# Row norms turned by DMA, one more norm between feed-forward units, and a softmax moved ahead of a value projection

## The chip, the cores and the metric

The kernel runs on one core of a Trainium2 chip. Its time is that of one launch in device microseconds. The engines are TensorE (PE), VectorE (DVE), ScalarE (ACT) and GpSimd (POOL); SyncE (SP) issues all DMAs of this kernel. The profile is one execution on that core.

## What is computed

A decoder layer on 32 x 64 tokens of width 512, cut to what matters here:

```python
x = x + autocorrelation(layernorm(x))
x = x + cross_attention(layernorm(x), ctx, mask, bias, Wq, Wk, Wv, Wo)
x = x + ffn(layernorm(x))

def cross_attention(h, ctx, ...):
    q, k, v = h @ Wq, ctx @ Wk, ctx @ Wv
    p = softmax(q @ k.T / sqrt(128) + bias, masked)
    return (p @ v) @ Wo

def ffn(h):
    return (silu(h @ Wg) * (h @ Wu)) @ Wd
```

There are 32 heads of width 128; Wg, Wu and Wd (512 x 1376 and back) come as 4-bit numbers.

## The kernel before

The 2048 tokens are 16 tiles of 128 rows, in four chunks of four tiles. The residual stream lies in `x1`, one row a partition. Matmuls need the normalised rows with features on partitions, as `xT`. Every f32 operand is split into two f16 halves, high and low, and a product is three matmuls (`PASSES`); so each split is an ACT pass for the high half and a DVE or POOL pass for the low one.

Three blocks follow each other, with all engines waiting for each other between them: the mixing (autocorrelation, whose end also writes `xT` for the attention), `attention_phase` and `ffn_phase`. The order on each engine is the order of the code.

**Attention.** A step (i, c) is a pair of heads i (16 pairs) and a chunk c (4 chunks). In `step` PE projects queries and keys of the step after, takes `heads` (probabilities times values) of this step, projects the values of the step after, takes its `score`, and then this step's `output` projection. Each `project` fills the two banks of `proj_ps`; ACT (`proj_hi`) and DVE (`proj_lo`) empty them. DVE runs the softmax (`softmax_top`, `softmax_end`) with ACT's exponentials, and the probabilities are transposed by SP: `turn_probs`, L746 to L747, two DMA transposes a step, which `heads` waits for. The four tiles of an output share the two banks of `out_ps`, so tile t + 2 waits until DVE's `add_rows` has added tile t to `x1`.

**Norms.** `RowNorm` (L1161) normalises the four tiles of a chunk: DVE's `statistics`, `aggregate`, `root` (a reciprocal square root in steps) and `normalise`, ACT's `hi` (L1219), POOL's or DVE's `lo` (L1223). PE's `turn` (L1234) then transposes 16 blocks of each half into two PSUM banks, and `out_act` (L1243) and `out_dve` (L1247) copy them to `xT`. There are five of them. `tail` takes the last two tiles for the attention itself: the mixing block leaves it over, and the attention's prologue does it; its columns of `xT` are read by step (0, 2) for the first time. `norms[0]` to `norms[2]` are the feed-forward's norms of chunks 0 to 2, made in the last pair of heads (i = 15) as each chunk becomes final; all three are turned in step (15, 3), where nothing is left to project. The fifth is made within the feed-forward.

**Feed-forward.** 44 units: unit n is chunk n // 11 and block n % 11 of 128 inner features. In a unit PE takes 8 groups of two matmuls (L1417) into four banks, and four `down` of three matmuls (L1432) for unit n - 2: 28 matmuls of 128x512. ACT and DVE empty the banks (`group_out`, L1467 and L1520). POOL adds the gate's parts (L1560), ACT takes the sigmoid, POOL multiplies (L1565), DVE multiplies by the up part (`product`, L1526), ACT and POOL split the result (L1479, L1569). When a chunk's 11 units are through, ACT copies its four output tiles out and DVE's `add_down` (L1530) adds one of them in each of units 13 to 16, 24 to 27 and 35 to 38. The fourth chunk's norm is spread over the first units: statistics in units 0 to 3, aggregate in 4, root in 4 to 6, normalise in 7 and 8 (two tiles each), the split in 9. It is turned at the head of units 16 and 18 (`TURNS`), through two of the four banks. Unit 33 is the first that reads it.

SP's queue in this block loads the down weights and then stores the output tiles in order, each once DVE has added it.

## Time and profile before

| | |
|---|---|
| median of 3 runs | 2006.18 us (2004.49 to 2006.76) |
| the profiled execution | 2011.41 us, its span 2009.4 us |
| TensorE's granted clock, mean | 0.99 |
| PE, DVE, ACT, POOL busy | 1934.5, 1352.8, 743.9, 355.8 us |
| DMA transposes by SP | 128 |

Times in rows are microseconds from the span's start. In a row of the timeline stand the start, the length, the engine, the line, the operation, what it writes and reads, and how many instructions are merged; in brackets the idle time before it and what ended it. The attention runs from about 226 to 1717, the feed-forward from there to the end.

### The profile page before, as it was taken

The page shows a single profiled execution, that of the slowest core. Times are in us where ns is not written, and L with a number is a line of the kernel's source. Part 1 is how long each engine was busy: PE and PEld are TensorE (multiplying, and loading weights), DVE is VectorE, ACT ScalarE, POOL GpSimd, SP SyncE. Part 2 cuts the span into 40 slices and gives each one's busy share as a digit, 9 for nine tenths or more (in the row PEclk, how much of TensorE's full clock was granted, in tenths as well). Part 3 has the DMA queues.
Part 4 walks back from the last instruction along what each step waited for, and adds up shares of the span by engine and source line. Part 5 has one row for each costly group of instructions (what it writes and reads, how often), then busy time and mean ns, then how long its engine had stood idle before and what let it go on. Part 6 is the DMA issues. An engine that isn't in the chain of part 4 may idle for free. (4 is left out here: it accounts for less than half of the span.)

```text
span 2009.4 us, 38694 instructions
## 1 busy us (share of the span) xinstructions
PE 1934.5 (96%) x16624; PEld 1096.8 (55%) x16624; DVE 1352.8 (67%) x2466; ACT 743.9 (37%) x1195; POOL 355.8 (18%) x253
## 2 busy tenths in 40 slices
PE   5899799999999999999999999999999998899998
PEld 4666455565555655556555565555655555334443
DVE  4888656666666666666666666765666658787776
ACT  4677323233232323333232323232332323455554
POOL 2333200000000001000010000010000001465665
PEclk8999899999999999999999999999999999999999
DMA  4000221321212121322212121212212110100000
GB/s 157 22 22 12 71 69 28 89 64 48 77 44 73 39 73 43 87 65 55 72 45 78 39 72 42 75 37 59 64 26 66 27 22 12 58 1 22 22 11 32
DMA packets 190475, 101.52 MB, mean 51 GB/s; under 512 B 144736, under 2 KB 176224, under 8 KB 190048
## 3 DMA queue, kind: packets, MB, share of 16 engines
q1 hardware_dynamic: 190304, 99.05, 18.1%
q8 instruction: 131, 2.15, 0.4%
q14 instruction: 40, 0.33, 0.1%
HBM read 75.16 MB, written 7.08 MB: 41 GB/s over the span
## 5 line engine op out<-in xcount | busy, mean ns | idle before, releaser
L94 PE MATMUL out_ps<-wo_split,headsT 128*128 128x512 f16 x1536 | 350.7, 380 | 1.0 <-DVE x L1072 1.0
L94 PE MATMUL proj_ps<-cT,wk_split 128*128 128x512 f16 x1536 | 343.7, 380 | 4.7 <-DVE qT L1024 4.7
L94 PE MATMUL proj_ps<-xT,wq_split 128*128 128x512 f16 x1536 | 343.3, 380 | 4.2 <-DVE wq_split L1016 3.7
L94 PE MATMUL proj_ps<-wv_split,cT 128*128 128x256 f16 x3072 | 346.5, 273 | 0.0
L94 PEld LDWEIGHTS proj_ps<-wv_split,cT 128*128 128x128 f16 x3072 | 295.4, 98 | 36.6
L809 POOL TENSOR_TENSOR bias<-bias,mask 128x512 f32<-128x512 f32 x64 | 84.5, 1321 | 1044.0 <-DMA bias<-in_fside_Bx32xSxS 1044.0
L94 PEld LDWEIGHTS proj_ps<-cT,wk_split 128*128 128x128 f16 x1536 | 150.5, 98 | 187.9 <-issue 5.3
L94 PEld LDWEIGHTS proj_ps<-xT,wq_split 128*128 128x128 f16 x1536 | 150.5, 98 | 186.4 <-DVE wq_split L1016 4.2
L94 PEld LDWEIGHTS out_ps<-wo_split,headsT 128*128 128x128 f16 x1536 | 139.7, 98 | 183.1 <-DVE x L1072 43.3
L1024 DVE SCALAR_TENSOR_TENSOR kT<-proj_ps,kT 128x512 f16<-128x512 f32 x128 | 88.5, 692 | 195.8 <-ACT kT L938 195.8
L1520 DVE SCALAR_TENSOR_TENSOR part<-group_ps,gu_scale,part 128x512 f32<-128x512 f32 x220 | 160.4, 747 | 65.5 <-PE group_ps L1417 30.4
L1024 DVE SCALAR_TENSOR_TENSOR v<-proj_ps,v 128x512 f16<-128x512 f32 x128 | 88.5, 692 | 166.7 <-ACT v L938 166.7
L1417 PE MATMUL group_ps<-xT,gu_int 128*128 128x512 f16 x704 | 182.8, 381 | 9.6 <-DVE part L1520 5.1
L1024 DVE SCALAR_TENSOR_TENSOR qT<-proj_ps,qT 128x512 f16<-128x512 f32 x128 | 88.3, 691 | 123.2 <-ACT qT L938 123.0
L1072 DVE SCALAR_TENSOR_TENSOR x<-out_ps,x 128x512 f32<-128x512 f32 x256 | 169.4, 683 | 0.0
L938 ACT ACTIVATE kT<-proj_ps 128x512 f16<-128x512 f32 x128 | 76.4, 597 | 243.1 <-PE proj_ps L94 243.1
L938 ACT ACTIVATE v<-proj_ps 128x512 f16<-128x512 f32 x128 | 76.4, 597 | 224.8 <-PE proj_ps L94 224.8
L1432 PE MATMUL down_ps<-wd_split,inner 128*128 128x512 f16 x528 | 143.7, 384 | 4.3 <-POOL inner L1569 2.5
L938 ACT ACTIVATE qT<-proj_ps 128x512 f16<-128x512 f32 x128 | 76.3, 597 | 168.6 <-PE proj_ps L94 168.3
L1417 PEld LDWEIGHTS group_ps<-xT,gu_int 128*128 128x128 f16 x704 | 66.5, 98 | 100.3 <-DVE part L1520 16.9
L944 ACT ACTIVATE exps<-scores 128x512 f32<-128x512 f32 x64 | 40.4, 631 | 207.5 <-DVE scores L1041 207.5
L949 ACT ACTIVATE probs<-exps 128x512 f16<-128x512 f32 x64 | 40.3, 630 | 162.0 <-DVE exps L1054 162.0
(151 smaller groups left out, 2174.6 us busy)
## 6 DMA issues: line engine op xcount, KB each, us to landing
bias<-in_fside_Bx32xSxS SPq DMA_DIRECT2D x64, 256.0 KB, 3.0
room<-in_L_xattn_Wq SPq DMA_DIRECT2D x16, 512.0 KB, 4.0
room<-in_L_xattn_Wk SPq DMA_DIRECT2D x16, 512.0 KB, 5.0
room<-in_L_xattn_Wv SPq DMA_DIRECT2D x16, 512.0 KB, 6.0
room<-in_L_xattn_Wo SPq DMA_DIRECT2D x16, 512.0 KB, 6.7
gu_raw<-in_gu_q SPq DMA_DIRECT2D x11, 512.0 KB, 4.4
out<-x SPq DMA_DIRECT2D x16, 256.0 KB, 2.0
x<-in_x SPq DMA_DIRECT2D x1, 3072.0 KB, 17.2
```

The source lines that it names most:

```text
L94: mm = eng.matmul(out, lhs(a, k), rhs(b, k), start=(first and n == 0 and m == 0), stop=(last and n == end and m == len(PASSES) - 1))
L809: pool.tensor_tensor(rows, rows, mask[:, c * NG:(c + 1) * NG, :], ALU.add).then_inc(s_biasmask, 1)
L938: act.activation(proj_target(w, c, h, 0), proj_ps[:, h, :], ACT.Copy, scale=proj_scale(w)).then_inc(s_proj_hi, 1)
L944: act.activation(e[:, :, :], s[:, :, :], ACT.Exp).then_inc(s_exp, 1)
L949: act.activation(ps[:, c % 2, 0, :, :], e[:, :, :], ACT.Copy).then_inc(s_prob_hi, 1)
L1024: dve.scalar_tensor_tensor(proj_target(w, c, h, 1), proj_ps[:, h, :], proj_scale(w), proj_target(w, c, h, 0), ALU.mult, ALU.subtract).then ...
L1072: dve.scalar_tensor_tensor(rows, out_ps[:, t % 2, :], 2.0 ** -(SH_V + SH_W), rows, ALU.mult, ALU.add).then_inc(s_added, 1)
L1417: mm = pe.matmul(group_ps[:, at % BANKS, :], g.gu_int[:, j, b, :], xT[:, a, b % KT, c * CH:(c + 1) * CH], start=(a == 0), stop=(a == 1))
L1432: mm = pe.matmul(down_ps[:, t, :], inner[:, n % RING, a, t * P:(t + 1) * P], wd[:, j, b, :], start=(j == 0 and m == 0), stop=(j == NT - 1 ...
L1520: dve.scalar_tensor_tensor(held(n, b), group_tile(b), scale(n, b), held(n, b), ALU.mult, ALU.add).then_inc(s_dve_out, 1)
```

## The change

1. `RowNorm.turn` moves from PE to SP: for each half and tile one DMA transpose of 128x512 straight into `xT`. PE's transposes and the copies of ACT and DVE go, for all five norms; who needs the rows waits with `wait_turned`.
2. Only chunks 0 and 1 have their norm in the attention. Chunk 0's is turned on SP behind the probabilities of step (15, 2), chunk 1's behind those of step (15, 3), and SP waits for the latter before the block ends.
3. Chunks 2 and 3 have theirs in the feed-forward, from unit 0 and unit 17 on. SP turns chunk 2's behind the weight loads, chunk 3's between the fourth and the fifth store. PE waits for the turned rows at units 0, 11, 22 and 33.
4. In step (15, 2) the scores of (15, 3) come ahead of its value projection, and with them the softmax.

```diff
-        norms = [RowNorm(g, c + 1, c * TT, TT, norm_small, norm_xn, norm_xs[c], norm_banks) for c in range(NCH - 1)]
+        norms = [RowNorm(g, c + 1, c * TT, TT, norm_small, norm_xn, norm_xs[c]) for c in range(NCH - 2)]
...
+        def last_turn(i, c):
+            return i == NP - 1 and c == NCH - 2
...
                 turn_probs(i, c)
+                if i == NP - 1 and c > 1:
+                    norms[c - 2].turn(sp)
...
-            pairs(sp, step_and_unpack, lambda: None)
+            pairs(sp, step_and_unpack, lambda: tail.turn(sp))
+            norms[1].wait_turned(sp)
...
                 heads(i, c)
-                if more:
+                if more and last_turn(i, c):
+                    score(*after(i, c))
+                    project(2, *after(i, c))
+                elif more:
                     project(2, *after(i, c))
                     score(*after(i, c))
-                else:
-                    turn_norm(norms[1])
                 output(i, c)
-                if not more:
-                    turn_norm(norms[2])
...
                 heads_lo(i, c)
...
+                if more and last_turn(i, c):
+                    softmax_top(*after(i, c))
+                    softmax_end(*after(i, c))
+                    prob_lo(*after(i, c))
+                    proj_lo(2, *after(i, c))
+                    add_rows(i, c, (0, 1))
+                    dve.wait_ge(g.n_lo, norm.index)
+                    norm.normalise(dve)
+                    add_rows(i, c, (2, 3))
+                    return
...
-    def turn(self, pe, a):
+    def turn(self, sp):
         g = self.g
...
+        for a in range(2):
+            sp.wait_ge((g.n_hi, g.n_lo)[a], self.index + 1)
+            for t in range(self.tiles):
+                at = (self.tile + t) * P
+                sp.dma_start_transpose(g.xT[:, a, :, at:at + P], self.xs[:, a, t, :]).then_inc(g.n_turned[self.index], 16)
...
-        norm = RowNorm(g, NCH, (NCH - 1) * TT, TT, norm_small, norm_xn, norm_xs, norm_banks)
+        norms = [RowNorm(g, c + 1, c * TT, TT, norm_small, norm_xn, norm_xs) for c in (NCH - 2, NCH - 1)]
+        STARTS = (0, NT + 6)
...
+            norms[0].turn(sp)
             for t in range(NCH * TT):
+                if t == TT:
+                    norms[1].turn(sp)
                 sp.wait_ge(s_sum, t + 1)
...
-                if n in TURNS:
-                    pe.wait_ge(s_dve_out, 5 * n - 2)
-                    norm.turn(pe, TURNS.index(n))
-                    down(n - 2, 0)
...
+                if n % NT == 0:
+                    pe.wait_ge(g.n_turned[n // NT + 1], 16 * 2 * TT)
```

PE's stream from the key projection of (15, 3) to the feed-forward, before (`oT_ps` are heads, `out_ps` an output, `room` and `norm_xs` hold the split norms):

```order
L94 MATMUL proj_ps<-cT,wk_split 128x512 x24
L94 MATMUL oT_ps<-probsT,v 128x64 x48
L94 MATMUL proj_ps<-wv_split,cT 128x256 x48
L94 MATMUL score_ps<-kT,qT 64x64 x48
L94 MATMUL out_ps<-wo_split,headsT 128x512 x24
L1234 MATMUL proj_ps<-ident,room 128x128 x32
L94 MATMUL oT_ps<-probsT,v 128x64 x48
L1234 MATMUL proj_ps<-ident,room 128x128 x32
L94 MATMUL out_ps<-wo_split,headsT 128x512 x24
L1234 MATMUL proj_ps<-ident,norm_xs 128x128 x32
L653 UNCONDITIONAL_BRANCH
L1404 UNCONDITIONAL_BRANCH
```

and now:

```order
L94 MATMUL proj_ps<-cT,wk_split 128x512 x24
L94 MATMUL oT_ps<-probsT,v 128x64 x48
L94 MATMUL score_ps<-kT,qT 64x64 x48
L94 MATMUL proj_ps<-wv_split,cT 128x256 x48
L94 MATMUL out_ps<-wo_split,headsT 128x512 x24
L94 MATMUL oT_ps<-probsT,v 128x64 x48
L94 MATMUL out_ps<-wo_split,headsT 128x512 x24
L653 UNCONDITIONAL_BRANCH
L1363 UNCONDITIONAL_BRANCH
```

The 96 transposes are gone, and the scores stand ahead of the value projection.

DVE's stream in step (15, 2), from the heads' low halves on, before:

```order
L1065 SCALAR_TENSOR_TENSOR headsT<-oT_ps,headsT 128x8x64 x2
L1024 SCALAR_TENSOR_TENSOR v<-proj_ps,v 128x512 x2
L1031 SCALAR_TENSOR_TENSOR scores<-score_ps,bias 128x512
L1035 TENSOR_REDUCE row<-scores 128x8
L1038 TENSOR_SCALAR row<-row 128x8
L1072 SCALAR_TENSOR_TENSOR x<-out_ps,x 128x512
L1041 TENSOR_TENSOR scores<-scores,row 128x512
L1072 SCALAR_TENSOR_TENSOR x<-out_ps,x 128x512
L1212 TENSOR_SCALAR norm_xn<-x,norm_mean_var,norm_rstd 128x512 x4
L1047 TENSOR_REDUCE row<-exps 128x8
L1050 TENSOR_SCALAR row<-row 128x8
L1052 RECIPROCAL row<-row 128x8
```

and now:

```order
L1045 SCALAR_TENSOR_TENSOR headsT<-oT_ps,headsT 128x8x64 x2
L1011 SCALAR_TENSOR_TENSOR scores<-score_ps,bias 128x512
L1015 TENSOR_REDUCE row<-scores 128x8
L1018 TENSOR_SCALAR row<-row 128x8
L1021 TENSOR_TENSOR scores<-scores,row 128x512
L1027 TENSOR_REDUCE row<-exps 128x8
L1030 TENSOR_SCALAR row<-row 128x8
L1032 RECIPROCAL row<-row 128x8
L1034 TENSOR_TENSOR exps<-exps,row 128x512
L1039 TENSOR_TENSOR probs<-exps,probs 128x512
L1004 SCALAR_TENSOR_TENSOR v<-proj_ps,v 128x512 x2
L1052 SCALAR_TENSOR_TENSOR x<-out_ps,x 128x512 x2
```

Value's low halves and the added rows (`x<-out_ps,x`) moved behind the whole softmax, and normalise with them.

SP's stream from step (15, 1) to the end, before:

```order
L752 DMA bias<-in_fside_Bx32xSxS_0 128x8x64
L747 DMA_TRANSPOSE probsT<-probs 128x4x128 x6
L653 UNCONDITIONAL_BRANCH
L1393 UNCONDITIONAL_BRANCH
L1397 DMA wd_split<-wd_kept 128x1024 x11
```

and now:

```order
L754 DMA bias<-in_fside_Bx32xSxS_0 128x8x64
L749 DMA_TRANSPOSE probsT<-probs 128x4x128 x4
L1201 DMA_TRANSPOSE xT<-room 128x4x128 x8
L749 DMA_TRANSPOSE probsT<-probs 128x4x128 x2
L1201 DMA_TRANSPOSE xT<-room 128x4x128 x8
L653 UNCONDITIONAL_BRANCH
L1349 UNCONDITIONAL_BRANCH
L1353 DMA wd_split<-wd_kept 128x1024 x11
L1201 DMA_TRANSPOSE xT<-room 128x4x128 x8
L1360 DMA out<-x 128x512 x4
L1201 DMA_TRANSPOSE xT<-room 128x4x128 x8
L1360 DMA out<-x 128x512 x12
```

Four times eight transposes are added, two of these groups ahead of the weight loads and one between stores; four more stand in the prologue.

DVE's stream in units 23 to 25 now, from the last steps of the root on:

```order
L1473 SCALAR_TENSOR_TENSOR part<-group_ps,gu_scale,part 128x512 x3
L1479 TENSOR_TENSOR inn<-inn,part 128x512
L1473 SCALAR_TENSOR_TENSOR part<-group_ps,gu_scale,part 128x512 x2
L1181 TENSOR_SCALAR room<-x,norm_mean_var,norm_rstd 128x512 x2
L1483 TENSOR_TENSOR x<-x,half 128x512
L1473 SCALAR_TENSOR_TENSOR part<-group_ps,gu_scale,part 128x512 x3
L1479 TENSOR_TENSOR inn<-inn,part 128x512
L1473 SCALAR_TENSOR_TENSOR part<-group_ps,gu_scale,part 128x512 x2
L1181 TENSOR_SCALAR room<-x,norm_mean_var,norm_rstd 128x512 x2
L1483 TENSOR_TENSOR x<-x,half 128x512
L1473 SCALAR_TENSOR_TENSOR part<-group_ps,gu_scale,part 128x512 x3
```

The norm's instructions stand between the groups; before, units 24 and 25 held only the additions (`x<-x,half`).

## Rows read from the trace of the kernel before

**Rows 1.** The page's table of engines: busy us, share of the span, instructions.

```profile
PE 1934.5 (96%) x16624; PEld 1096.8 (55%) x16624; DVE 1352.8 (67%) x2466; ACT 743.9 (37%) x1195; POOL 355.8 (18%) x253
```

**Rows 2.** Timeline, steps (15, 2) and (15, 3) and the feed-forward's start.

```profile
1684.45 1.29 DVE L1065 SCALAR_TENSOR_TENSOR headsT<-oT_ps,headsT 128x512 f16<-128x512 f32 x2
1687.01 0.69 DVE L1024 SCALAR_TENSOR_TENSOR v<-proj_ps,v 128x512 f16<-128x512 f32 x1 [0.67 <-ACT v L938]
1690.93 1.91 DVE L1212 TENSOR_SCALAR norm_xn<-x,norm_mean_var,norm_rstd 128x512 f32<-128x512 f32 x4
1694.52 1.28 DVE L1072 SCALAR_TENSOR_TENSOR x<-out_ps,x 128x512 f32<-128x512 f32 x2
1695.17 1.89 ACT L1219 ACTIVATE room<-norm_xn 128x2048 f16<-128x2048 f32 x1
1697.14 4.07 POOL L1223 TENSOR_TENSOR room<-norm_xn,room 128x2048 f16<-128x2048 f32 x1 [19.50 <-ACT room L1219]
1704.47 2.75 PE L94 MATMUL out_ps<-wo_split,headsT 128*128 128x512 f16 x12
1716.15 0.69 DVE L1247 COPY xT<-proj_ps 128x1024 f16<-128x1024 f16 x1 [0.72 <-PE proj_ps L1234]
1717.13 5.09 SPq L1397 DMA_DIRECT2D wd_split<-wd_kept  x11
1717.17 4.48 PE L1417 MATMUL group_ps<-xT,gu_int 128*128 128x512 f16 x20 [1.05 <-PEq L653]
```

**Rows 3.** Timeline, the attention's prologue.

```profile
244.86 0.61 PE L1234 MATMUL out_ps<-ident,norm_xs 128*128 128x128 f16 x8
245.31 5.40 PE L94 MATMUL proj_ps<-wv_split,cT 128*128 128x256 f16 x48
251.99 0.41 DVE L1247 COPY xT<-out_ps 128x512 f16<-128x512 f16 x1
252.32 0.68 DVE L1031 SCALAR_TENSOR_TENSOR scores<-score_ps,bias 128x512 f32<-128x512 f32 x1
252.50 5.34 PE L94 MATMUL proj_ps<-xT,wq_split 128*128 128x512 f16 x24 [0.46 <-issue]
257.23 0.63 ACT L949 ACTIVATE probs<-exps 128x512 f16<-128x512 f32 x1 [1.92 <-DVE exps L1054]
```

**Rows 4.** Windows: stretch, us; PE, PEld, DVE, ACT, POOL busy; clock, DMA, GB/s.

```profile
1739.35:1796.02 56.67, 52.27 (x225) 21.11 (x224) 46.19 (x70) 26.23 (x41) 32.18 (x25) 0.97 0.00 0
1750.42:1753.83 3.41, 3.41 (x10) 1.19 (x9) 1.97 (x4) 1.14 (x2) 1.92 (x2) 0.50 0.00 0
1809.04:1843.98 34.94, 32.49 (x173) 15.20 (x172) 26.22 (x38) 17.24 (x27) 20.40 (x16) 1.00 0.08 30
1843.98:1886.28 42.30, 42.30 (x197) 19.11 (x196) 30.64 (x43) 23.33 (x39) 25.47 (x22) 1.00 0.02 7
1886.28:1905.08 18.80, 18.60 (x86) 7.97 (x85) 15.52 (x22) 8.98 (x15) 12.18 (x9) 1.00 0.11 43
```

**Rows 5.** Timeline of two key projections behind a wait, and one window.

```profile
238.00 7.03 PE L94 MATMUL proj_ps<-cT,wk_split 128*128 128x512 f16 x24 [2.52 <-DVE qT L1024]
259.45 5.35 PE L94 MATMUL proj_ps<-cT,wk_split 128*128 128x512 f16 x24 [1.61 <-DVE qT L1024]
238.30:241.70 3.40, 3.40 (x10) 1.19 (x9) 2.19 (x4) 1.06 (x1) 1.17 (x1) 0.50 0.02 5
```

**Rows 6.** Line L747 of SP, ns min/median/max; its landing, us.

```profile
L747 SPq DMA_TRANSPOSE probsT<-probs x128: 1191/1252/1467, 257.9 to 1696.6; - x128
DMA to landing us min/median/max: 2.4/2.5/4.1
```

**Rows 7.** Timeline of DVE in units 7, 10 and 25.

```profile
1767.29 2.01 DVE L1212 TENSOR_SCALAR room<-x,norm_mean_var,norm_rstd 128x512 f32<-128x512 f32 x2
1784.42 3.99 DVE L1526 TENSOR_TENSOR inn<-inn,part 128x512 f32<-128x512 f32 x1
1885.55 1.21 DVE L1530 TENSOR_TENSOR x<-x,half 128x512 f32<-128x512 f32 x1
```

More of the change, by code:

```diff
@@ L691, in attention_phase @@
                        norm_xs[2][:, 0, :, :].rearrange("p t n -> p (t n)").bitcast(F32).rearrange("p (t n) -> p t n", t=QT),
-                       norm_xs[2][:, 1, :, :].rearrange("p (a t) n -> p a t n", a=2),
-                       [out_ps[:, b, :].bitcast(F16).rearrange("p (k n) -> p k n", k=2) for b in range(2)])
+                       norm_xs[2][:, 1, :, :].rearrange("p (a t) n -> p a t n", a=2))
         s_w = g.s_w
@@ L818, in _ @@
                                            ALU.subtract).then_inc(g.s_d_lo, 1)
-            for norm in norms[:-1]:
+            for norm in norms:
                 norm.lo(pool)
@@ L828, in project @@
                     pe.wait_ge(s_wlo[w], i + 1)
+                if w == 0 and i == 0 and c == NCH - 1:
+                    tail.wait_turned(pe)
                 src = g.xT if w == 0 else g.cT
@@ L879, in output @@
                              lambda b, h: ws[3][:, b, h, :], range(HP)).then_inc(s_out, 1)
-            def turn_norm(norm):
-                for a in range(2):
-                    norm.turn(pe, a)
             def prologue():
@@ L955, in heads_hi @@
                                    scale=2.0 ** -SH_P).then_inc(s_heads_hi, 1)
-            def norm_out(norm):
-                for a in range(2):
-                    norm.out_act(act, a)
             def prologue():
@@ L986, in step @@
                 heads_hi(i, c)
-                if more:
+                if more and not last_turn(i, c):
                     proj_hi(2, *after(i, c))
@@ L993, in step @@
                     prob_hi(*after(i, c))
+                    if last_turn(i, c):
+                        proj_hi(2, *after(i, c))
                     at = unpacked_at(i, c)
@@ L1073, in add_rows @@
                                              ALU.mult, ALU.add).then_inc(s_added, 1)
-            def norm_out(norm):
-                for a in range(2):
-                    norm.out_dve(dve, a)
             def prologue():
@@ L1145, in step @@
                     softmax_end(*after(i, c))
-                if not more:
-                    dve.wait_ge(g.n_lo, norm.index)
-                    norm.normalise(dve)
                 add_rows(i, c, (2, 3))
-                if not more:
-                    norm.lo(dve)
-                    norm_out(norm)
                 if more:
@@ L1448, in _ @@
                     group(n, 2 * t + 1)
-                    if n > 1 and not (n in TURNS and t == 0):
+                    if n > 1:
                         down(n - 2, t)
@@ L1499, in _ @@
                     inner_hi(n - 1)
-                if n == 9:
-                    norm.hi(act)
+                for norm, start in zip(norms, STARTS):
+                    if n == start + 9:
+                        act.wait_ge(g.n_turned[norm.index - 1], 16 * 2 * TT)
+                        norm.hi(act)
                 if c > 0 and j == 0:
@@ L1532, in _ @@
             for n in range(UNITS):
-                if n in TURNS:
-                    norm.out_dve(dve, TURNS.index(n))
                 group_out(n, 2)
@@ L1539, in _ @@
                 group_out(n, 5)
-                if n < TT:
-                    norm.statistics(dve, (n,))
-                if n == TT:
-                    norm.aggregate(dve)
-                if TT <= n < TT + RSQRT_PARTS:
-                    norm.root(dve, (n - TT,))
-                if n in (7, 8):
-                    norm.normalise(dve, (2 * n - 14, 2 * n - 13))
+                for norm, start in zip(norms, STARTS):
+                    m = n - start
+                    if 0 <= m < TT:
+                        norm.statistics(dve, (m,))
+                    if m == TT:
+                        norm.aggregate(dve)
+                    if TT <= m < TT + RSQRT_PARTS:
+                        norm.root(dve, (m - TT,))
+                    if m == 7:
+                        dve.wait_ge(g.n_lo, norm.index)
+                        if norm.index == NCH - 1:
+                            dve.wait_ge(g.n_turned[1], 16 * 2 * TT)
+                    if m in (7, 8):
+                        norm.normalise(dve, (2 * m - 14, 2 * m - 13))
                 if added_in(n) is not None:
@@ L1576, in _ @@
                 silu(n)
-                if n == 9:
-                    norm.lo(pool)
+                for norm, start in zip(norms, STARTS):
+                    if n == start + 9:
+                        norm.lo(pool)
             inner_lo(UNITS - 1)
@@ L1611, in build @@
         g.s_w = [ctx.enter_context(nc.semaphore(f"s_{w}_raw")) for w in ("wq", "wk", "wv", "wo")]
-        g.n_chain, g.n_ready, g.n_hi, g.n_lo, g.n_turned, g.n_out_act, g.n_out_dve = (
-            ctx.enter_context(nc.semaphore(f"n_{x}")) for x in
-            ("chain", "ready", "hi", "lo", "turned", "out_act", "out_dve"))
+        g.n_chain, g.n_ready, g.n_hi, g.n_lo = (
+            ctx.enter_context(nc.semaphore(f"n_{x}")) for x in ("chain", "ready", "hi", "lo"))
+        g.n_turned = [ctx.enter_context(nc.semaphore(f"n_turned{k}")) for k in range(NCH + 1)]
         with nc.sbuf_tensor("cT", [P, 2, KT, TOK], F16) as g.cT:
```

61 lines of the change are left out of this document (4 added, 57 removed).

## The prediction

> **What bounds the kernel now.** I read the engine table first [rows 1]: TensorE (PE) is busy 96% of a span of 2009.4 us. Such a kernel gets shorter only where PE stands still, so I looked in the timeline for PE's gaps at the places that the diff touches. The end of attention [rows 2] has the longest: the last output projection starts at 1704.47, then PE waits for the third chunk's norm, and the feed-forward opens at 1717.17, 0.33 after DVE's last copy (1716.15 + 0.69). At the head of attention [rows 3] eight transposes stand between PE's key and value projections, and a copy of 0.41 stands in front of VectorE's (DVE's) first softmax. In the feed-forward I cut the span at PE's first matmul of a unit, and read the stretches in the table by windows [rows 4]. Units 19 to 25 take 42.30, 6.043 each, and PE is never idle. Units 4 to 11, with the last chunk's norm among them, take 56.67 against 8 x 6.043 = 48.34: 8.33 too many. Of these, 1.7 are due to 3.41 us at a granted clock of 0.50 (1.2 GHz, half of what 2.4 GHz would have done is missing). Units 14 to 18, with the two turns, take 34.94 against 30.22: 4.72 too many. Units 26 to 28, with only the additions of the down projection, take 18.80 against 18.13: 0.67.
>
> **Head of attention.** Gone are 16 PE transposes and two copies each on ScalarE (ACT) and DVE. The first softmax starts at 252.32, right behind the copy, and PE's next key projection waits for it. Without the first eight transposes PE starts the value projection 0.45 earlier (244.86 for 245.31); without the copy DVE is free another 0.33 earlier (251.99 for 252.32): **-0.8**. The four DMA transposes stand on SP between the first loads and the third bias load, with nothing due there, and PE reads their columns three steps later, so they cost nothing. The price may be the clock. PE's wait before that key projection, now 1.61, becomes 1.61 + 1.4 - 0.8 = 2.2, since PE itself is ahead by both sets of transposes and the wait behind them (about 1.4). After 1.61 PE went on at 2.4 GHz (24 matmuls in 5.35); after 2.52 the granted clock was 0.50 for 3.4 us and 24 took 7.03, that is 1.7 more [rows 5]. So 0 to +1.7, and 2.2 lies between the two.
>
> **End of attention.** I write the new order out with the durations of [rows 2, 3]. DVE's heads of (15,2) end at 1685.74 as before, and the softmax of (15,3) starts there, its scores having gone ahead of the value projection. From its start to the end of the probabilities' high half takes 5.54 (252.32 to 257.86), the low half 0.69 more: 1691.2 and 1691.9. Behind them on DVE stand value's two low halves (0.69 each, to 1693.3), two added rows (1.28, to 1694.5) and the second chunk's normalise (1.91, to 1696.4, where it was 1692.84). ACT's high half (1.89) then ends at 1698.3 and POOL's low half (4.07) at 1702.4. Now SP: a transpose occupies it 1.252 us and lands 2.5 after its issue [rows 6], so the four high ones go out until 1703.3 and the four low ones until 1708.3, and the last has landed at 1707.1 + 2.5 = 1709.6. PE is earlier. The second half of its output of (15,2) waits for the first added row, 1693.9; 2.75 more, twice that at 1.2 GHz, and the heads of (15,3) are due. Their halves on ACT stand behind the norm's, the last output is 2 x 2.75, and with the last addition it ends between 1706.3 and 1709. So SP ends the phase, 0.33 later the next block opens, at 1709.9 in place of 1717.2: **-7.3**. The moved scores are worth next to nothing by themselves: they bring the heads forward, but push the second chunk's normalise, which SP's chain hangs on, back by 3.5. If the last landing takes 4.1, the slowest of 128, the gain is 5.7.
>
> Here a page speaks. The rows show 1.252 us of SP for one transpose [rows 6]. The Trainium skill (Advanced Engine Details and Errata, X-Bar Transpose) says that transposing DMAs are as fast as plain ones, at an expected 350 to 400 GB/s. By that rate, an estimate, eight transposes of 128 KB would take 2.8 us in place of 10. What such a thing would make of the time here is the second rival.
>
> **Feed-forward, added.** Units 0 to 9 now hold the third chunk's norm in place of the last one's, with the same instructions: 0. The last chunk's norm goes to units 17 to 26. Its price is that of units 4 to 11, **+6.6** without the slow stretch. Its statistics, one instruction a unit, cost nothing: units 19 to 25 leave DVE 11.66 of idle, 1.7 a unit. But here it meets the additions, which stand in units 24 to 27 [rows 7]. Two rows of normalise (2.01) and an addition follow each other in units 24 and 25; in unit 27 an addition comes behind POOL's split of 4.07, which stretches DVE's product beside it to 3.99. An addition of 1.21 costs 0.22 where DVE has slack (0.67 over three units) and 1.21 where it has none; I take 0.65 in three units, since the norm leaves little slack, and 0.22 in the fourth, less the 0.67 that is paid already: **+1.5**. The ends are 0 (hidden in the norm's own stall) and 2.9 (three times 1.21). SP's turn of the last chunk holds back the stores from tile 4 on until unit 27's split and 10 us of issues are past; nothing waits for a store until the end, 15 units later. PE's waits at units 22 and 33 come some ten and four units after their turns, so they are over before PE gets there.
>
> **Feed-forward, removed.** The two turns, with 32 PE transposes and four copies: -4.72. The additions of units 13 to 16 then cost what they do in units 26 to 28, 0.67: **-4.1**.
>
> **Sum.** -0.8 - 7.3 + 6.6 + 1.5 - 4.1 = -4.1 with a slow clock at neither place. At unit 21 PE meets the same stall as at unit 4, after which the clock fell; around unit 15 gaps of the turn left it at 1.00 [rows 4]. Two places, each about even, at 1.7 each: I take one, **-2.4**. The profiled execution took 2011.41, so its like would take 2009.0. It stands 5.2 above the median of 2006.18 of the runs shown; I apply the difference to the median: **2003.8**.
>
> **Rivals.**
> - The stalls hide more: the additions vanish in them (-1.5) and the clock falls nowhere: -5.6, 2000.6. For it: DVE is busy only 46.19 of the 56.67 of units 4 to 11. Against: POOL and DVE already stretch each other there [rows 7]. 0.20.
> - Transposes go out like plain loads, eleven of which take SP 5.09 at 1717.13, 0.46 each [rows 2]. The low ones are then out by 1704.3 and landed by 1706.4, PE and DVE end the phase around 1707.4, and the gain grows by 2.1: -4.5, 2001.7. This is how the page's rule would show here. Against: of 128 transposes none took less than 1.19. 0.06.
> - **Slower: transposes in a row wait for each other's landing.** The trace never has more than a pair. At 2.5 each, eight take 20, attention ends at 1718.3, and the gain of 7.3 becomes a loss of 1.1 or so: sum +6.0, 2012.2. The sum is zero at 1.55 a transpose and slower by more than can be told from 2.05. Against: in a pair the second goes out at 1.25, before the first has landed. 0.09.
> - The clock falls at both places and the additions cost their 2.9: -4.1 + 3.4 + 1.4 = +0.7, 2006.9. 0.10.
> - That the change does only part of what it says is the forecast itself: a norm moved out of attention's end comes back between units at nearly the price it had (7.3 won, 8.1 paid).
>
> **Numbers.** Forecast 0.55, rivals 0.20, 0.06, 0.09 and 0.10. A measurement of this kernel cannot tell less than 0.2% (4.0 us) from no change. The forecast and the fourth rival lie within that, the first two beyond it on the fast side for the most part, the third on the slow side. With the forecast's own spread (-5 to +1): faster 0.28, within 0.59, slower 0.13. The range runs from the first rival, with the clock at unit 4 spared too (-6.6), to the fourth with a late landing (+2.8): 1999.6 to 2009.0. It leaves out the third.
>
> **What would show it.** Right: the feed-forward's first matmul about 8 us earlier, behind SP's last landing; transposes 1.25 apart; units 21 to 28 longer than 48.3 by 7 to 10; units 14 to 18 near 31. Wrong: over 1.5 between transposes, PE or DVE last at the end of attention, or a norm between units that costs under 4 or over 12.

## The result: 2003.97 us, and the profile after

| | |
|---|---|
| changed kernel, median of 20 runs | 2003.97 us (2000.94 to 2010.07) |
| kernel before, 20 runs beside it | 2006.18 us (2002.77 to 2008.87) |
| ratio | 0.9986, 95% interval 0.9980 to 0.9992 |
| the profiled execution after | 2001.76 us, span 1999.7 us, mean granted clock 0.99 |
| the same pair compared once more, apart | 2006.98 (11 runs) against 2005.72 (15 runs): 1.0002, 0.9991 to 1.0012 |

The forecast of 2003.8 lies beside the first median. The second comparison could not tell the two kernels apart. So the change is worth two thousandths at most, and single runs of either kernel are spread over more than that. (The ratio is the recorded estimate and not the quotient of the two medians, which is 0.9989 and 1.0006.)

I cut three traces at the same matmuls of PE. A fall of the clock, in what follows, is a stretch of some microseconds in which TensorE's granted clock stood at 0.50 (1.2 GHz) and not at 1.00 (2.4 GHz). The columns are the kernel before, the changed kernel, and the changed kernel in the second comparison; the last is what the prediction had for the difference.

| stretch, us | before | after | after, second | predicted |
|---|---|---|---|---|
| start to the first query projection | 228.82 | 227.29 | 226.18 | 0 |
| to the key projection of step 2 | 53.45 | 51.03 | 54.73 | -0.8 to +0.9 |
| to the key projection of (15, 3) | 1392.55 | 1392.36 | 1392.38 | 0 |
| to the feed-forward's first matmul | 42.35 | 35.34 | 35.34 | -7.3 |
| to the end | 292.27 | 293.66 | 296.47 | +4.0, with a clock fall +5.7 |
| span | 2009.44 | 1999.69 | 2005.10 | |

**End of attention.** The timeline of the changed kernel, the rows that answer to [rows 2]:

```profile
1687.69 1.28 DVE L1004 SCALAR_TENSOR_TENSOR v<-proj_ps,v 128x512 f16<-128x512 f32 x2
1688.89 1.28 DVE L1052 SCALAR_TENSOR_TENSOR x<-out_ps,x 128x512 f32<-128x512 f32 x2
1689.62 2.76 PE L94 MATMUL out_ps<-wo_split,headsT 128*128 128x512 f16 x12 [3.28 <-DVE x L1052]
1690.09 1.91 DVE L1181 TENSOR_SCALAR norm_xn<-x,norm_mean_var,norm_rstd 128x512 f32<-128x512 f32 x4
...
1692.02 1.91 ACT L1188 ACTIVATE room<-norm_xn 128x2048 f16<-128x2048 f32 x1 [4.00 <-DVE norm_xn L1181]
...
1693.96 10.37 SPq L1201 DMA_TRANSPOSE xT<-room  x8
1694.01 4.06 POOL L1192 TENSOR_TENSOR room<-norm_xn,room 128x2048 f16<-128x2048 f32 x1 [20.52 <-ACT room L1188]
...
1695.84 5.34 PE L94 MATMUL out_ps<-wo_split,headsT 128*128 128x512 f16 x24 [2.64 <-ACT headsT L946]
...
1701.22 0.69 DVE L1052 SCALAR_TENSOR_TENSOR x<-out_ps,x 128x512 f32<-128x512 f32 x1 [0.60 <-PE out_ps L94]
1706.00 5.36 SPq L1353 DMA_DIRECT2D wd_split<-wd_kept  x11
1706.03 7.26 PE L1376 MATMUL group_ps<-xT,gu_int 128*128 128x512 f16 x20 [4.84 <-PEq L653]
```

The last addition ends at 1701.91 and PE's last output at 1701.18, but the block closes only when SP is done: its eight transposes run from 1693.96 to 1704.33, SP waits for the last landing, and the weight loads go out at 1706.00. PE stands still for 4.84. That is the predicted chain (norm on DVE, high half on ACT, low half on POOL, SP) with SP last. The feed-forward's first matmul came 35.34 after the key projection of (15, 3), where the prediction's times give 35.1.

The line of the transposes of `xT` in the changed kernel, ns min/median/max, and their landing, us, against [rows 6]:

```profile
L1201 SPq DMA_TRANSPOSE xT<-room x32: 1189/1267/2127, 1670.2 to 1891.6; - x32
...
DMA to landing us min/median/max: 2.4/2.5/4.1
```

One occupies SP for 1.27, and the eight at the end of attention go out 1.30 apart on average. They do not wait for each other's landing of 2.5, so the slower rival fell.

**Feed-forward.** Windows of the changed kernel: units 4 to 11, 14 to 18, 21 to 28, and unit 22 (us; PE, PEld, DVE, ACT, POOL busy; clock, DMA, GB/s):

```profile
1729.10:1783.33 54.23, 50.67 (x225) 20.73 (x224) 46.14 (x70) 26.02 (x41) 33.10 (x25) 1.00 0.13 20
...
1796.03:1826.92 30.89, 30.74 (x142) 13.46 (x141) 25.49 (x37) 14.97 (x25) 19.86 (x16) 1.00 0.09 35
1839.00:1896.45 57.45, 50.58 (x226) 20.79 (x225) 49.89 (x74) 27.96 (x45) 34.62 (x25) 1.00 0.14 35
1845.05:1853.45 8.40, 6.38 (x29) 2.57 (x28) 7.52 (x14) 3.01 (x5) 3.99 (x4) 1.00 0.00 0
```

Units 14 to 18 fell from 34.94 [rows 4] to 30.89: the turns are gone, -4.05. Units 21 to 28 took 49.01 in the kernel before and take 57.45: the last chunk's norm with its meetings, +8.44. Two places of those units in the timeline, some rows of DVE, POOL and PE:

```profile
1872.68 2.01 DVE L1181 TENSOR_SCALAR room<-x,norm_mean_var,norm_rstd 128x512 f32<-128x512 f32 x2
...
1874.62 0.68 DVE L1483 TENSOR_TENSOR x<-x,half 128x512 f32<-128x512 f32 x1
...
1875.22 2.25 DVE L1473 SCALAR_TENSOR_TENSOR part<-group_ps,gu_scale,part 128x512 f32<-128x512 f32 x3
1876.02 0.60 PE L1376 MATMUL group_ps<-xT,gu_int 128*128 128x512 f16 x2 [0.59 <-DVE part L1473]
...
1883.70 4.07 POOL L1192 TENSOR_TENSOR room<-room 128x2048 f16<-128x2048 f32 x1
1883.79 4.52 DVE L1479 TENSOR_TENSOR inn<-inn,part 128x512 f32<-128x512 f32 x1
...
1889.04 1.26 PE L1376 MATMUL group_ps<-xT,gu_int 128*128 128x512 f16 x4 [1.85 <-DVE part L1473]
```

Around 1874 DVE does 2.01 of normalise and 0.68 of addition in one go, and PE waits 0.59 for the next scaling of a group. In unit 27 POOL's split of 4.07 starts 0.09 ahead of DVE's product; the product, 0.68 where POOL is idle, ends 0.54 after the split, and PE waits 1.85. The Trainium skill (SBUF — State Buffer, Who interferes with whom) has a VectorE operation with two SBUF inputs and a GpSimd operation that reads SBUF exclude each other for a whole instruction, the later one waiting; these two rows agree, 4.07 on POOL and 4.52 on DVE.

**The clock.** The second profile of the changed kernel has 1.2 GHz where the first has 2.4. Its windows: unit 5, units 21 to 28, and unit 22:

```profile
1736.68:1746.77 10.09, 8.07 (x29) 3.01 (x28) 7.77 (x16) 3.58 (x6) 4.25 (x4) 0.83 0.00 0
...
1842.93:1901.86 58.93, 52.27 (x225) 21.30 (x224) 49.91 (x74) 28.15 (x45) 34.61 (x25) 0.97 0.13 34
1848.98:1859.08 10.10, 8.08 (x30) 3.01 (x29) 8.01 (x16) 3.63 (x6) 4.46 (x5) 0.83 0.00 0
```

And its granted clock at the end of attention:

```profile
1700.20:1703.60 3.40, 3.40 (x10) 1.20 (x9) 0.69 (x1) 0.00 (x0) 0.49 (x1) 0.50 0.57 113
```

Unit 22 takes 8.40 with the clock at 1.00 throughout and 10.10 with part of it at 0.50: 1.7 a fall, as the prediction took it. At the end of attention the falls cost the changed kernel nothing: the last addition ended 33.98 after the key projection of (15, 3) in place of 31.23, still ahead of SP, and the feed-forward opened at 35.34 both times. SP's lead is thin, though: the kernels below without the fourth norm and with the prologue's turn on PE have the same end of attention, their falls there last longer, the last addition ends at 35.16 and 35.14, and the feed-forward opens 0.3 behind it, at 35.48 and 35.47. And where no fall came before SP's end, one came behind it: in the first profile the clock stood at 0.50 from 1704.9 to 1711.7, after PE's wait of 4.84, and the first 20 matmuls took 7.26, against 4.48 in the kernel before [rows 2]. So it was in the two other traces below in which PE waited longest at that place (3.16 and 13.86): in these three, units 0 to 3 took 22.52 to 23.08, in the eleven others 21.90 to 22.33. SP's lateness thus cost the first profile about 1 more inside the feed-forward.

### The profile page after: what moved, and what is told of

Same layout as the page of the kernel before. It is cut to its first block and busy times, and to the rows that moved or that the text cites. A ratio compares the mean times of both kernels' runs of the same rounds, so it can differ in the third digit from the quotient of the medians.

```text
span 1999.7 us, 38416 instructions
## 1 busy us (share of the span) xinstructions
PE 1922.8 (96%) x16480; PEld 1085.1 (54%) x16480; DVE 1349.1 (67%) x2455; ACT 733.9 (37%) x1185; POOL 360.5 (18%) x254
```

## The experiments

Each line of the table is one kernel: its median, its ratio to the kernel before on the same chip (none for a single run), and from its trace the way from the key projection of (15, 3) to the feed-forward and units 21 to 28.

| kernel | runs | us | ratio | to the feed-forward | units 21 to 28 |
|---|---|---|---|---|---|
| changed | 20 | 2003.97 | 0.9986 (0.9980 to 0.9992) | 35.34 | 57.44 |
| changed, second | 11 | 2006.98 | 1.0002 (0.9991 to 1.0012) | 35.34 | 58.93 |
| plain copies | 1 | 2004.24 | | 34.30 | 57.46 |
| late turn | 10 | 2003.85 | 0.9983 (0.9970 to 0.9995) | 34.33 | 57.49 |
| scores back | 10 | 2007.15 | 0.9997 (0.9987 to 1.0006) | 35.91 | 59.51 |
| rows added early | 1 | 2005.35 | | 34.76 | 59.47 |
| third norm back | 1 | 2007.5 | | 49.86 | 48.98 |
| no fourth norm | 1 | 1997.37 | | 35.48 | 49.00 |
| last norm from unit 13 | 10 | 2003.91 | 0.9987 (0.9976 to 0.9998) | 35.36 | 53.49 |
| norms row by row | 4 | 1997.87 | 0.9962 (0.9948 to 0.9976) | 35.36 | 51.05 |
| row by row, late turn | 4 | 1988.69 | 0.9919 (0.9905 to 0.9933) | 31.29 | 51.07 |
| the same, scores back | 4 | 1995.46 | 0.9943 (0.9926 to 0.9961) | 37.11 | 51.03 |
| prologue's turn on PE | 10 | 2003.20 | 0.9984 (0.9974 to 0.9993) | 35.47 | 58.90 |

The changed kernel once more:

> The changed kernel once more, for the spread between executions and as the base of the kernels beside it. Theory: 0.997 to 0.999 of the kernel before, units 21 to 28 in 57.4 or, with a slow clock at unit 22, 59.5; from the key projection of (15,3) to the feed-forward 35 to 36. Rival (the gain is chance): ratio 1.000 and more.

The second batch's 1.0002 lies above the first's interval. Its trace differs from the first one by the falls shown above, by a prologue that is 3.7 longer (one more fall in it, and a later first key projection), and by nothing else that I found.

### Is it SP that ends attention?

Plain copies for the second chunk's eight transposes, so that this kernel leaves those rows unturned:

```diff
-                sp.dma_start_transpose(g.xT[:, a, :, at:at + P], self.xs[:, a, t, :]).then_inc(g.n_turned[self.index], 16)
+                if self.index == 2:
+                    sp.dma_start(g.xT[:, a, :, at:at + P], self.xs[:, a, t, :].rearrange("p (k q) -> p k q", k=KT)).then_inc(g.n_turned[self.index], 16)
+                else:
+                    sp.dma_start_transpose(g.xT[:, a, :, at:at + P], self.xs[:, a, t, :]).then_inc(g.n_turned[self.index], 16)
```

> The second chunk's eight DMA transposes are plain DMAs of the same bytes (its columns of the transposed rows are left wrong). Theory: a transpose holds SP 1.27 us, a plain DMA about 0.5, so the low halves are out 2 us behind POOL's split and the phase ends with DVE's last row: 31.5 to 32 us from the key projection of (15,3) to the first feed-forward matmul. Rival (transposes are as fast as plain DMAs): 35.4 as in the changed kernel, and 1.27 a plain DMA as well.

The line of the plain copies, ns min/median/max, and their landing:

```profile
L1202 SPq DMA_DIRECT2D xT<-room x8: 593/648/692, 1694.2 to 1700.4; - x8
...
DMA to landing us min/median/max: 2.3/2.4/2.4
```

A plain copy of the same size occupies SP 0.65, a transpose 1.27; both land 2.4 to 2.5 after their issue. The Trainium skill's rule (Advanced Engine Details and Errata, X-Bar Transpose), that transposing DMAs are as fast as plain ones, holds here for the landing and not for the queue that issues them. With plain copies SP was out at 1701.02, and the feed-forward opened 1.04 earlier, not 2.1: the clock had fallen twice, the last addition ended at 33.98, and PE and DVE closed the phase.

Late turn: the second chunk's transposes behind the weight loads.

```diff
-                if i == NP - 1 and c > 1:
-                    norms[c - 2].turn(sp)
+                if i == NP - 1 and c == NCH - 2:
+                    norms[0].turn(sp)
...
-            norms[1].wait_turned(sp)
+            g.late = norms[1]
...
+            g.late.turn(sp)
             norms[0].turn(sp)
```

> The second chunk's eight transposes are issued behind the weight loads of the feed-forward, and SP no longer waits for them at the end of attention. From PE's key projection of (15,3) to the feed-forward's first matmul it was 42.3 us before and is 35.4 in the changed kernel. Theory: SP's eight transposes and the last landing end the phase; DVE's last added row is done 3.8 us earlier, so 31.5 here, and some 4 us off the median of the changed kernel. Rival: PE and DVE end it anyway, 35.4 stays. Units 11 and later do not wait for the late transposes in either theory.

Its timeline at the end of attention, PE, DVE's last addition and SP:

```profile
1692.91 4.41 PE L94 MATMUL out_ps<-wo_split,headsT 128*128 128x512 f16 x12 [3.30 <-DVE x L1052]
...
1700.21 7.03 PE L94 MATMUL out_ps<-wo_split,headsT 128*128 128x512 f16 x24 [2.07 <-ACT headsT L946]
...
1707.27 0.69 DVE L1052 SCALAR_TENSOR_TENSOR x<-out_ps,x 128x512 f32<-128x512 f32 x1 [0.60 <-PE out_ps L94]
1708.24 4.16 SPq L1353 DMA_DIRECT2D wd_split<-wd_kept  x9
```

With SP out of the way the next block opens 0.3 after DVE's last addition. But the gain is 1.0, not the 3.8 that I expected: behind the wait of 3.30 the same 12 matmuls take 4.41 (2.76 in the changed kernel's trace), and behind that of 2.07 the 24 take 7.03 (5.34). I had put the undisturbed 31.23 into the sum. What SP adds to PE and DVE is thus 3.8 at 2.4 GHz throughout (35.34 - 31.23, less the 0.3), 1.0 with the falls that five of these traces show there, in which the last addition ends between 33.98 and 34.04, and nothing with the longer falls of the two named above. Of the traces with the changed kernel's end of attention only its own first one had no fall there. The ratio, 0.9983 against 0.9986, shows no gain that can be told from none, where some 4 us were expected.

### What are the moved scores worth?

```diff
-            return i == NP - 1 and c == NCH - 2
+            return False
```

> Scores and softmax of (15,3) go back behind its value projection, all else as changed. Theory: SP's chain hangs on the second chunk's normalise, which comes earlier again, while the heads come later and have slack: 34.5 to 35.5 us from the key projection to the feed-forward, the same within noise. Rival: the heads' wait for the probabilities is what the change removed, so it comes back: 38 to 39, some 3 us slower than the changed kernel.

The end of attention in its timeline, SP and DVE's last addition:

```profile
1694.75 2.50 SPq L749 DMA_TRANSPOSE probsT<-probs  x2
1697.29 10.46 SPq L1201 DMA_TRANSPOSE xT<-room  x8
...
1709.13 0.69 DVE L1052 SCALAR_TENSOR_TENSOR x<-out_ps,x 128x512 f32<-128x512 f32 x1 [0.60 <-PE out_ps L94]
```

The phase grew by 0.57, and here PE and DVE ended it (35.58). So while SP's turn stays in the phase the moved scores are worth next to nothing, as predicted. The median is 3.2 above the changed kernel's, near what the rival said, but the phase holds only 0.57 of it; this trace also has falls at units 22 and 29, and the intervals of the two ratios overlap. The reason given for the small worth was wrong: SP's first transpose goes out 23.05 after the key projection of (15, 3) with the scores back and 23.28 with them moved, so the normalise that they push back costs SP's chain 0.2, not 3.5. With the scores back SP's two turns of the probabilities, due later, stand in front of the norm's.

Three kernels tell what PE and DVE do once SP is less in the way. First the rows added early, on DVE in step (15, 2), with SP's turn still in the phase:

```diff
                     softmax_end(*after(i, c))
+                    add_rows(i, c, (0,))
                     prob_lo(*after(i, c))
+                    add_rows(i, c, (1,))
                     proj_lo(2, *after(i, c))
-                    add_rows(i, c, (0, 1))
```

> One order on DVE changed, at the end of attention alone: the first two added rows of (15,2) go out before and between the low halves of the probabilities, not behind the value's. My theory: PE gets through its output of (15,2) earlier and the last addition ends earlier than 31.23, near 29; but SP's chain of eight transposes hangs on the normalise, which ends where it did, so that the feed-forward's first matmul stays 35.3 (within 0.4) behind the key projection of (15,3). Rival, that PE's wait for the added row is what the phase hangs on: 33 or less.

PE's wait of 3.28 for the added row became 0.72, but the phase shrank only by 0.58, and the last addition ended at 32.33, not near 29: the clock fell at 1698.2, and the last output took 7.03. The normalise did not end where it did, as I had expected, but 0.6 earlier, because the first row fits into DVE's wait for the probabilities, and SP's chain moved with it. So neither account gave the number. Then late turn, norms row by row (below) and rows added early together, with the second chunk's high half on ACT behind the last heads:

```diff
+                if not more:
+                    norms[1].hi(act)
...
-                    if norm_of(i, c):
+                    if norm_of(i, c) and not last_turn(i, c):
                         norm_of(i, c).hi(act)
```

> The spread norms, the second chunk's transposes behind the weight loads, and at the end of attention the first two added rows of (15,2) ahead of value's low halves and ACT's high half of the norm behind the heads'. Theory: PE waits for the first added row 1 us in place of 3.3 and for the heads 1 us less, so the clock stays up and the feed-forward opens 30 to 31 us after the key projection of (15,3) (35.4 as changed, 34.3 with the late turn alone at a slow clock); with the spread norms 12 to 15 us less than the changed kernel, 1989 to 1993. Rival: PE's chain at the end is bound elsewhere, 34 stays, 1993 to 1997.

The feed-forward opened at 31.29, 4.05 earlier than in the changed kernel, and all four runs lie between 1988.21 and 1991.20: this version beats both kernels. The clock did not stay up as expected (the last output took 7.03). And of the 9.9 between its profiled execution and that of norms row by row, the end of attention holds 4.1; 4.3 lie in the prologue, which the edit leaves alone; so not all that these four runs gain on norms row by row is shown to be the edit's. Last, the same without the moved scores, and so without the early rows and with ACT's high half in its old place:

> Both edits of spread_late_turn (norms row by row between units, the second chunk's turn behind the first chunk's weights), but the scores of the last attention step in their old place behind its value projection, and so its DVE order in the old code too. SP cannot end attention here, so this shows what the moved scores are worth with PE and DVE at the end. My theory: the probabilities of the last step are ready some 3 later, the heads too, and the feed-forward's first matmul comes 34.5 to 36 behind the key projection of (15,3), against 31.29 in spread_late_turn; time 1990 to 1994. Rival, that the moved scores are worth nothing even without SP at the end: 31 to 32, and 1988 to 1990.

PE, in the timeline of that kernel:

```profile
1697.62 1.47 PE L94 MATMUL oT_ps<-probsT,v 64*128 64x64 f16 x48 [6.50 <-DMA probsT<-probs]
...
1701.16 8.20 PE L94 MATMUL out_ps<-wo_split,headsT 128*128 128x512 f16 x24 [2.07 <-ACT headsT L946]
```

And its window over PE's wait and what follows:

```profile
1693.30:1707.00 13.70, 7.31 (x62) 3.42 (x63) 4.08 (x7) 3.32 (x4) 4.06 (x1) 0.50 0.09 19
```

The phase is 5.8 longer, the time 6.8. PE idles 6.50 for the last probabilities, the clock stays at 0.50 for 13.7 us, and the last output takes 8.20 in place of 7.03. Late turn alone, with moved scores and late rows, stood at 34.33, between the two. In the attention it differs from this kernel by the moved scores alone: with SP out of the phase they are worth 2.8 (37.11 against 34.33), and the early rows with ACT's order 3.0 (34.33 against 31.29). All three have falls there, of different lengths, and each is a single trace.

### Is the norm's move an exchange at par?

No fourth norm:

```diff
-        norms = [RowNorm(g, c + 1, c * TT, TT, norm_small, norm_xn, norm_xs) for c in (NCH - 2, NCH - 1)]
-        STARTS = (0, NT + 6)
+        norms = [RowNorm(g, c + 1, c * TT, TT, norm_small, norm_xn, norm_xs) for c in (NCH - 2,)]
+        STARTS = (0,)
...
-                if t == TT:
-                    norms[1].turn(sp)
...
-                if n % NT == 0:
+                if n % NT == 0 and n < 3 * NT:
```

> The fourth chunk's norm is left out altogether (its statistics, normalise, split and transposes; unit 33 does not wait). Theory: it costs what its instructions on DVE, ACT and POOL cost in units 21 to 28: these eight take 49.0 (eight times 6.04 and 0.67 for the additions) against 57.4 in the changed kernel, the stores' delay costs nothing, and the first norm's units 4 to 11 stay at 54 to 57. Rival: part of the cost lies in SP's transposes and held stores or in the clock, then other units move too or units 21 to 28 stay above 51.

Units 21 to 28 in its window:

```profile
1841.88:1890.88 49.00, 48.81 (x225) 21.57 (x224) 37.63 (x52) 26.11 (x44) 30.50 (x24) 1.00 0.06 22
```

All 8.44 were this norm's. Units 4 to 11 of this kernel hold the first norm, without additions and without a fall; they take 54.99, 6.65 more than eight times 6.043, beside the 6.6 of the forecast. If a norm costs as much at either place, 1.8 of the 8.44 are the meetings. Third norm back:

```diff
-            return norms[c - 1] if i == NP - 1 and 0 < c < NCH - 1 else None
+            return norms[c - 1] if i == NP - 1 and c > 0 else None
...
+            norms[2].turn(sp)
             norms[1].wait_turned(sp)
+            norms[2].wait_turned(sp)
...
-        STARTS = (0, NT + 6)
+        STARTS = (0,)
```

> The third chunk's norm is back at the end of attention, turned by DMA; the fourth's is in units 0 to 9 as before. Theory: the transposes by SP are slow for a norm that everything waits for: high half by 1704, SP's eight at 1.27 and a landing, the feed-forward opens about 45 us after the key projection of (15,3), against 42.3 before with PE's transposes and 35.4 as changed; the feed-forward takes 286 to 288. So some 2 us slower than the changed kernel. Rival: the DMA turn is what gains, 38 to 40 us, and with the cheaper feed-forward faster than the changed kernel by 4.

The end of its attention, normalise, SP and PE:

```profile
1703.84 1.91 DVE L1185 TENSOR_SCALAR norm_xn<-x,norm_mean_var,norm_rstd 128x512 f32<-128x512 f32 x4
...
1707.71 10.60 SPq L1205 DMA_TRANSPOSE xT<-norm_xs  x8
...
1720.03 2.25 SPq L1357 DMA_DIRECT2D wd_split<-wd_kept  x5
1720.07 2.29 PE L1378 MATMUL group_ps<-xT,gu_int 128*128 128x512 f16 x5 [13.86 <-PEq L653]
```

PE waits 13.86 behind eight transposes that only the third chunk needs, and the feed-forward opens at 49.86, not at the 45 expected; its last output had also run at 1.2 GHz for the most part (8.29). From the key projection of (15, 3) to the end this kernel takes 49.86 + 285.31 = 335.2, the changed one 329.0 and 331.8 in its two traces, and the kernel before, with PE's turns, 334.6. These are single traces. In them, turning by DMA wins nothing as long as the third norm stays in the attention; it is the move that wins.

Last norm from unit 13:

```diff
-        STARTS = (0, NT + 6)
+        STARTS = (0, NT + 2)
```

> One number changed: the last chunk's norm starts four units earlier, in units 13 to 22, so that its normalise, split and turn no longer stand beside the additions of units 24 to 27. My theory: these meetings cost 1.5 to 1.8 (the measured 8.44 of units 21 to 28 less the 6.6 of the norm). Units 12 to 28, 113.1 in the changed kernel against 17 x 6.043 = 102.7, should take 110.7 to 111.4; with a granted clock of 0.50 behind the stall, 1.7 to 2.4 more. Rival, that an addition is hidden where it meets the norm and the norm itself costs 8.4 there: 113 still.

Units 12 to 28 of this kernel:

```profile
1782.75:1894.77 112.02, 106.31 (x478) 44.68 (x476) 92.47 (x136) 56.60 (x94) 70.02 (x53) 1.00 0.10 29
```

That is 1.1 less than the 113.12 of the changed kernel, between the two accounts: expected were 110.7 to 111.4, or 113. Unit 24, where a split and an addition still meet, takes 7.85; unit 11, the same place of the first norm without an addition, takes 6.79. The meetings cost at least 1.1.

Norms row by row: the start at unit 13, and normalise, split and turn one row of tiles a unit.

```diff
+                    t = n - start - 9
+                    if 0 <= t < TT:
...
+                        act.activation(norm.xs[:, 0, t, :], norm.xn[:, t, :], ACT.Copy).then_inc(p_hi, 1)
...
-                    if m in (7, 8):
-                        norm.normalise(dve, (2 * m - 14, 2 * m - 13))
+                    if 0 <= t < TT:
+                        dve.tensor_scalar(norm.xn[:, t, :], norm.rows(t), norm.mv[:, t, 0:1], norm.rstd[:, t:t + 1],
+                                          ALU.subtract, ALU.mult).then_inc(p_ready, 1)
...
+                    t = n - start - 10
+                    if 0 <= t < TT:
...
+                        pool.tensor_tensor(norm.xs[:, 1, t, :], norm.xn[:, t, :], norm.xs[:, 0, t, :],
+                                           ALU.subtract).then_inc(p_lo, 1)
```

> The two norms between units in smaller pieces: aggregate and the three root steps in four units, one row tile of normalise a unit, split by tile (ACT 0.5 us, POOL 1.0 us between the gate and the product with the sigmoid), and the fourth chunk's from unit 13 on, so that few pieces meet an addition. Theory: a norm's cost is not its work but the pieces that are longer than DVE's 1.6 us or POOL's gaps a unit; 2 to 4 us for each norm in place of 6.3 and 9.1, in all 7 to 11 us less than the changed kernel, 1992 to 1997. Rival: DVE and POOL pay for the same work wherever it stands (they stretch each other), 6 to 9 each, no gain.

Its units 4 to 11 and 12 to 28:

```profile
1732.80:1783.03 50.23, 49.47 (x225) 21.35 (x224) 42.72 (x70) 26.07 (x43) 30.35 (x26) 1.00 0.05 9
...
1783.03:1892.06 109.03, 105.42 (x477) 45.06 (x476) 89.85 (x136) 57.58 (x98) 73.81 (x58) 1.00 0.13 36
```

4.0 and 4.1 less than in the changed kernel's first trace, and no fall of the clock at either norm, in all three kernels of this kind. Against eight times 6.043 the third chunk's norm costs 1.9 in place of 5.9. Against the 104.66 that units 12 to 28 take without a fourth norm, the last chunk's costs 4.4 in place of 8.5. Expected were 2 to 4 each. So the same work in pieces that fit a unit's slack costs a third to a half of what it does in two lumps; for the last chunk the earlier start has a part in it, 1.1 by the run above.

### The prologue

Undone: the tail's norm is turned on PE, with two copies on ACT and two on DVE.

```diff
-            pairs(sp, step_and_unpack, lambda: tail.turn(sp))
+            pairs(sp, step_and_unpack, lambda: None)
...
                 project(1, 0, 0)
+                tail.turn_pe(pe, 0, banks)
                 project(2, 0, 0)
+                tail.turn_pe(pe, 1, banks)
                 score(0, 0)
```

> One part undone: the prologue's norm is turned on PE again, with its copies on ACT and DVE; everything else is as in the changed kernel. My theory: the stretch from the first query projection to the key projection of step 2 is decided by chance (what stands beside the mask's cast on POOL, and where the granted clock falls). The changed kernel and the variants that share its prologue took 50.4 to 54.9 there, which holds the 53.45 of the kernel before. So expected here 51 to 55.5, and a ratio to the kernel before within 0.002 of the changed kernel's (0.9986 and 1.0002 in two comparisons). Rival, that the turn by DMA is worth its predicted 0.8 and the 2.4 by which the first pair of profiles differed: the time is 2 to 3 us above the changed kernel's, 2007 to 2010.

Its ratio is that of the changed kernel. The stretch took 50.01 here, below the range I gave, and 53.45 in the kernel before, which turns on PE too; the twelve traces with the turn by DMA run from 50.36 to 54.90, their mean 52.85. The first key projection, ahead of every moved instruction, starts 6.67 to 9.19 after the first query projection in them, and 7.45 and 9.18 in the two with PE's turn. So the 2.4 by which the first pair of profiles differed lies within what either turn shows. The spread shrinks when the stretch is counted from the first key projection, and traces in which that projection took as long (5.34 or 7.03) are compared. The second key projection then starts between 0.36 earlier and 0.12 later with the turn by DMA than with PE's. From it to the key projection of step 2 are 22.83 with PE's turn, 22.82 in the one trace by DMA without a fall there, and 24.26 to 24.51 in the eleven with one. So in those eleven the prologue's part of the change costs 1.2 to 1.8; each of the two sets has a single trace with PE's turn to compare with.

## Why the prediction was right, and where it was not

- **Head of attention, -0.8 and a clock price of 0 to 1.7.** The gain was mis-sized: 0.36 at most, and 0.1 of loss in the changed kernel's first trace. The price was paid almost every time: the next key projection starts behind 3.00 (predicted 2.2; 2.63 to 3.03 in the twelve) and takes 7.04 in the changed kernel's trace. With a fall this part of the change is a loss. Of the twelve traces with the turn by DMA eleven have a fall at that projection, of the two with PE's turn none:

```profile
253.82 7.04 PE L94 MATMUL proj_ps<-cT,wk_split 128*128 128x512 f16 x24 [3.00 <-DVE qT L1004]
```

- **End of attention, -7.3.** Measured -7.0. SP last, at the place and for the reason predicted, in the changed kernel's two traces; the transposes 1.30 apart where 1.252 was taken. Late landing (4.1) did not come. What the forecast left out is the fall behind PE's wait for SP, about 1 in the first trace, and that PE and DVE, with longer falls, come as late as SP. The remark on the moved scores had the right size and a wrong reason: ACT and SP, not the normalise, held the old order's chain.
- **Norm between units, +6.6 and +1.5.** Measured +8.44 in all. Without it the units fell to 49.00. By difference to the first norm's 6.65 the meetings cost 1.8; of these, 1.1 was shown by moving the norm.
- **Turns removed, -4.1.** Measured -4.05.
- **Clock, one fall of two.** At the prologue's key projection it fell in eleven of twelve traces, at unit 22 in four of seven with the norm in lumps there; so between one and two, 1.7 each, and a little more than the forecast took. At unit 5, which the prediction left as it was, it fell in five of eleven, the kernel before among them. With -7.0, +8.44 and -4.05 these falls put the changed kernel within 3 us of the kernel before, on either side; the medians of the two comparisons differ by -2.2 and +1.3, the forecast said -2.4. In the first pair the stretch to the end grew by 1.4 and not by 4.0, chiefly because there the kernel before had a fall in unit 5 (units 4 to 11 took 2.45 longer than in the changed kernel) and spent 1.1 more in its last four units; in the second trace it grew by 4.2. That the first median came within 0.2 of the forecast is thus luck: single terms missed by more than that both ways, and the second pair of medians differs the other way. What decides a fall at a given place stays open.
- **Rivals.** Transposes that wait for each other: refuted by their spacing. Transposes as cheap to issue as plain copies: refuted, 1.27 against 0.65. Stalls that hide the additions: refuted by 57.45. Falls at both places: seen in three of the six traces that have the prologue's turn by DMA and the last norm in lumps from unit 17, so its 0.10 was too low for the falls; its 2.9 for the additions did not come, since 8.44 leaves 1.8 for them beside the norm's 6.6.

## What to carry to other kernels

Work moved from a phase's end into a busy loop is paid at nearly its old price if it lands there in lumps longer than the loop's slack; cut to a piece an iteration it cost a third to a half. Before a queue is given a chain at a phase's end, ask who there needs the result: the second chunk's turn was wanted eleven units later, yet it held the block open until it had landed. And when a bound is lifted, cost the next one at the clock that its waits leave PE with, not at the undisturbed one.

## What was not expected of the hardware

- At the end of attention the granted clock fell to 0.50 (1.2 GHz) behind PE's waits of 2 to 3.3 us in most traces but not in all: behind the same wait of 3.3 twelve matmuls took 2.76 in one trace and 4.41 in another. Around a wait of 6.50 it stood at 0.50 for 13.7 us. So a lifted bound can win less than its excess: 1.0 of 3.8 here.
- An SBUF-to-SBUF DMA transpose of 128 KB occupies SP twice as long as a plain copy of that size (1.27 against 0.65) and lands as soon after its issue.
